# Graph attention on one core: the probability-value product in four blocks of four key tiles per pair instead of eight blocks of one to three

### Which function is being tuned?

```python
q = (x @ Wq.T + bq).reshape(b, n, H, DK).transpose(0, 2, 1, 3)      # k and v alike
logits = jnp.einsum('bhqd,bhkd->bhqk', q, k) / np.sqrt(DK)
logits = logits + jnp.log(jnp.clip(adj, ADJ_MIN, None))[:, None, :, :]
attn = jax.nn.softmax(logits, axis=-1)
out = jnp.einsum('bhqk,bhkd->bhqd', attn, v)
out = out.transpose(0, 2, 1, 3).reshape(b, n, d) @ Wo.T + bo
return _layer_norm(x + out, gamma, beta)
```

### What was edited?

The product's eight tiles per quad are issued in two blocks of four instead of five blocks (quad 1) and three (quad 0). The blocks stand in steps 3, 6, 13 and 15. The inverse's broadcast for quad 0 goes from step 14 to 15, its normalisation from step 1 to step 0 of the next pair, the statistics of the first tile from step 9 to 13, and VectorE copies half a of step 15 where it copied that of step 2.

```diff
-PV_PREV = {2: (0,), 3: (1,), 4: (2, 3, 4), 5: (5,), 7: (6, 7)}
-PV_CUR = {12: (0, 1, 2), 14: (3, 4, 5), 15: (6, 7)}
-INV_STEPS = (14, 6)
-NORM_STEPS = (1, 8)
+PV_PREV = {3: (0, 1, 2, 3), 6: (4, 5, 6, 7)}
+PV_CUR = {13: (0, 1, 2, 3), 15: (4, 5, 6, 7)}
+INV_STEPS = (15, 6)
+NORM_STEPS = (0, 8)
...
-STATS_STEPS = (9, 14)
-VECTOR_TAKES_A = (2, 10, 11, 12, 13, 14)
+STATS_STEPS = (13, 14)
+VECTOR_TAKES_A = (10, 11, 12, 13, 14, 15)
```

### What did one profiled run look like?

How to read it: one execution, slowest core, us unless ns; L and a number is a source line. 1 busy time by engine, 2 the same in 40 slices (tenths; PEclk the granted TensorE clock), 3 DMA queues, 4 the chain that set the end, 5 groups by cost and what they waited for, 6 DMA issues and landing times.

```text
span 1142.4 us, 25054 instructions
## 1 busy us (share of the span) xinstructions
PE 1092.4 (96%) x9344; PEld 790.4 (69%) x9344; DVE 1021.5 (89%) x1780; ACT 1015.6 (89%) x1812; POOL 430.6 (38%) x359
## 2 busy tenths in 40 slices
PE   6389999999999999999999999999999999999995
PEld 5267777777767777777777777777777777766663
DVE  4389999999989999999999999999999999999993
ACT  4399999999989999999999999999999999899993
POOL 3002443333444314444323444334344432344434
PEclk9699999999999999999999999999999999999998
DMA  9866689976888769976898768997589777985433
GB/s 337 325 204 207 212 281 296 297 210 198 295 269 273 230 191 310 303 226 200 268 309 278 230 202 283 303 295 220 185 310 288 245 221 221 290 237 150 143 108 83
DMA packets 157623, 277.96 MB, mean 243 GB/s; under 512 B 15680, under 2 KB 87872, under 8 KB 157504
## 3 DMA queue, kind: packets, MB, share of 16 engines
q1 hardware_dynamic: 157504, 276.36, 76.4%
HBM read 126.36 MB, written 82.84 MB: 183 GB/s over the span
## 4 chain that ended last, share of the span: by engine, by line
PE 82%; ACT 5%; DMA 4%; DVE 3%; SPq 2%; issue 2%; POOL 2%; POOLq 0%; DVEq 0%
PE ring L569 27%; PE attn L598 20%; PE score L540 18%; PE ring L479 7%; PE ring L617 5%; PE ring L490 3%; ACT neg_logits L720 3%; ACT probs_T L773 2%; SPq L332 2%; PE ring L608 2%; DMA q_parts<-q_out 1%; PE proj L479 1%; DVE turned_probs L854 1%; DMA k_stack<-k_parts 1%; DMA probs_T<-turned_probs 1%
## 5 line engine op out<-in xcount | busy, mean ns | idle before, releaser
L839 DVE CUSTOM_DVE_ANT_0 neg_logits<-score,adj_log 128x1024 f32<-128x1024 f32 x512 | 616.5, 1210 | 66.9 <-PE score L540 63.6
L720 ACT ACTIVATE neg_logits<-neg_logits,neg_max 128x1024 f32<-128x1024 f32 x512 | 592.6, 1158 | 65.3 <-DVE neg_max L839 60.2
L569 PE MATMUL ring<-ident,neg_logits 128*128 128x128 f32 x3072 | 449.9, 276 | 1.0 <-ACT probs_T L773 0.9
L569 PEld LDWEIGHTS ring<-ident,neg_logits 128*128 128x128 f32 x3072 | 357.8, 140 | 133.4 <-issue 74.3
L773 ACT COPY probs_T<-ring 128x512 f32<-128x512 f32 x576 | 318.5, 583 | 31.9 <-PE ring L569 28.5
L957 POOL TENSOR_SCALAR adj_log<-adj_log 128x1024 f32<-128x1024 f32 x64 | 177.6, 2776 | 327.0 <-DMA adj_log<-adj 327.0
L540 PE MATMUL score<-k_stack,q_early 128*128 128x512 f32 x768 | 269.5, 434 | 26.9 <-DMA k_stack<-k_parts 18.7
L598 PE MATMUL attn<-probs_T,v_sb 128*32 128x256 f32 x4096 | 273.5, 385 | 0.1
L598 PEld LDWEIGHTS attn<-probs_T,v_sb 128*32 128x32 f32 x4096 | 107.4, 109 | 92.9 <-issue 48.7
L854 DVE STREAM_TRANSPOSE turned_probs<-neg_logits 128x1024 f32<-128x1024 f32 x128 | 158.4, 1238 | 3.5 <-DMA probs_T<-turned_probs 1.9
L987 POOL COPY inv_wide<-inv_sum 128x256 f32<-128x256 f32 x64 | 25.5, 398 | 357.5 <-DVE inv_sum L861 357.5
(11 more groups left out here) (59 smaller groups left out, 837.4 us busy)
## 6 DMA issues: line engine op xcount, KB each, us to landing
probs_T<-turned_probs SPq DMA_DIRECT2D x512, 128.0 KB, 3.8
adj_log<-adj SPq DMA_DIRECT2D x64, 512.0 KB, 5.9
k_stack<-k_parts SPq DMA_DIRECT2D x32, 1024.0 KB, 7.4
k_parts<-proj_out SPq DMA_DIRECT2D x56, 512.0 KB, 5.2
q_parts<-proj_out SPq DMA_DIRECT2D x56, 512.0 KB, 5.6
q_early<-q_parts SPq DMA_DIRECT2D x32, 512.0 KB, 5.7
x_raw<-xT SPq DMA_DIRECT2D x16, 512.0 KB, 7.1
q_early<-q_parts SPq DMA_DIRECT2D x32, 256.0 KB, 2.8
```

Source lines behind the costliest of these rows:

```text
L569: mm = nc.tensor.transpose(bank[:, k * P:(k + 1) * P], neg_logits[j % LSLOTS][:, kt * P:(kt + 1) * P], ident[:])
L720: nc.scalar.activation(neg_logits[j % LSLOTS][:], neg_logits[j % LSLOTS][:], ACT.Exp, bias=neg_max[j % LSLOTS][:], scale=-1.0, accum_out=r ...
L839: nc.vector.tensor_tensor_reduce(neg_logits[j % LSLOTS][:], score[j % 2][:], adj_log[(QT * g + t) % ADJ_SLOTS][:], -1.0, NEVER, ALU.add, A ...
```

### What were the times without the change?

| | before |
|---|---|
| time, median of 3 | 1143.23 us |
| profiled execution: its own time / span | 1144.24 / 1142.4 us |
| PE busy | 1092.4 us (96%) |
| VectorE (DVE) busy | 1021.5 us (89%) |
| ScalarE (ACT) busy | 1015.6 us (89%) |
| GpSimd (POOL) busy | 430.6 us (38%) |
| mean granted TensorE clock | 0.988 |

### Did it help?

The kernel now needs 1.4% more time.

| | before | after |
|---|---|---|
| time, median of the runs | 1143.82 us (4 runs) | 1158.93 us (4 runs, 1156.9 to 1164.08) |
| ratio, 95% interval | | 1.0138, 1.0103 to 1.0172 |
| profiled execution: its own time / span | 1144.24 / 1142.4 us | 1164.08 / 1162.3 us |
| PE busy | 1092.4 us (96%) | 1078.4 us (93%) |
| DVE busy | 1021.5 us (89%) | 1025.1 us (88%) |

What follows compares the result with a forecast made beforehand. The prediction took TensorE to set the pace, until VectorE or ScalarE has no idle time left. From 1143 us it took off 37 us of visit overhead and added 15 us of waits: 1121 us, range 1106 to 1138.

Steps and rivals of the forecast that it cites:

- What bounds the kernel: Steady stretch: TensorE sets the pace, busy 200.00 of 200.00 us, with VectorE (188.37) and ScalarE (187.06) just behind.
- What the change removes: Probability-value product: four of eight visits per pair go, each costing 0.14 + 0.15 = 0.29 us; 37 us over 32 pairs.
- What is given back: Long blocks in each pair: unevenness becomes waits between TensorE, ScalarE and VectorE, 0.45 us per pair, about 15 us in all.
- The rival given: Long blocks starve VectorE and ScalarE 0.6 us each, four times per pair; pair 0.4 us longer, 1156 us; slower given 0.08.

### Why was the prediction wrong?

The changed kernel took 1158.93 us where 1121 us was predicted and 1143.82 us was the time before. Two things made it slower. The 37 us of TensorE overhead that the change removes were lost again to waits, most of them for VectorE at fixed points of each pair: a pair took 33.85 us, before 33.75 us. And at the seven batch boundaries TensorE now waits for a load of keys, which made up 9.3 us of the 15.1 us between the medians.

**What bounds the kernel.** The prediction had TensorE set the pace before the change. That holds but for a little: it had work in 200.00 of 200.00 us, and with half of VectorE's transposes of heads 4 and 5 left out the kernel before got only 0.6% faster (1137.8 us, a pair from 33.75 to 33.57 us). The length of a pair was read as 34.3 us, where an ordinary one takes 33.75 us, and ScalarE's exponential and copy as 1.9 us, where the two rows named give 1.158 + 0.583 = 1.74 us; neither decides anything.

**What the change removes.** Four of the eight blocks of the probability-value product in each pair, at 0.14 us on entry and 0.15 us in the transposes behind, 1.16 us per pair and 37 us in all. This step held: the block of four tiles takes the 1.86 us computed and the merged transposes 0.87 us. TensorE's busy time in an ordinary pair fell by less, from 33.75 to 33.02 us; the ends of matmuls are modelled in the profile, so that is the rougher measure.

**What is given back.** This is the step that failed. The prediction allowed 0.45 us per pair for unevenness, an amount with no row behind it, from the fact that VectorE had 2 us idle in each pair. Measured, an ordinary pair of the changed kernel gave back all of its 1.16 us and 0.1 us more: 33.85 us against 33.75 us. Idle time was the wrong quantity. Each engine works through a fixed sequence, and TensorE depends on two points of VectorE's in every pair: the normalisation in step 8, which the output projection needs and which VectorE does only behind the logits of the unit whose scores TensorE has just made; and the ring bank that VectorE frees for the second half of the transposes in step 12. With no matmuls of the product left in steps 7 and 12, TensorE reached both points early and lost 0.46 and 0.65 us there in the pair read closely; in the pairs between, it lost 0.46 and 0.32 us there and 0.29 us in step 5, behind ScalarE. The Trainium skill says in "PSUM — Partial Sum Buffer", section "Engine vs sequencer instructions", that the queues of VectorE and ScalarE are strictly first in, first out; the trace agrees: the normalisation started at 581.51 us, right behind the logits that began at 580.36 us.

**One limit or two.** Lifting either limit alone showed nothing: in the changed kernel, with the normalisation a step earlier the pair took 33.90 us, and with VectorE's transposes of heads 4 and 5 halved 33.84 us. With both it took 33.35 us. So at least two limits of nearly the same length held the pair. The traces show a way round through VectorE's fixed order and, in every second pair, a run of ScalarE's and VectorE's work from step 15 to step 12 in which TensorE has no part (25.5 us with the normalisation moved). Even with both edits most of the gain stays out: the kernel before with the halved transposes takes 33.57 us per pair, so that the merged blocks save 0.22 us of their 1.16. The Trainium skill's "Perfetto Trace Analysis", section "Optimization Strategies", advises to optimise the engines that hold up TensorE; here halving these transposes, which took 6% off VectorE's busy time, was worth 0.01 us per pair until the order was changed as well.

**The rival given.** The prediction named starvation of VectorE and ScalarE in the long blocks, at 1156 us, as the strongest way to the other side. Its time is near the 1159 us measured, and that is luck: VectorE was idle for 2.1 us of an ordinary pair before the change and after it, not for another 2.4 us, and the pair got 0.1 us longer, not 0.4.

**What was not in the prediction at all.** The main cause of the slowdown as measured, apart from the missing gain, is a wait for one load of keys at each of seven batch boundaries. The new keys of heads 2 and 3 may not be loaded until the old ones are used up, with the scores that TensorE makes in step 8, and they are needed for the score product made in step 15. SyncE issues the load behind four regrouping transfers and a store, 4 to 5 us after the output projection; at the longest boundary that was 1.7 us after the old keys were free.

Two things changed. TensorE was ready for the score product 14.6 us after the output projection before and is ready after 13.6 us now, with one block on the way and not two; and the same load took 10.6 us in the mean where it had taken 8.6 us. The second seems to count for more, by one profiled execution of each kernel: with only the blocks of quad 1 (heads 4 to 7) merged TensorE came as late as before, the load took 10.5 us and a boundary pair was 1.6 us longer than the others; with only those of quad 0 merged TensorE came after 13.8 us, the load took 8.9 us and a boundary pair was 0.3 us longer than the others.

At the two boundaries with the longest waits the granted clock also fell to half behind the wait, which cost about 1.5 us each. The boundary pairs went from 34.19 to 35.99 us, 12.6 us in the profiled execution. With this load left out they fell to 33.84 us and the kernel to 1149.6 us, so the load, with its wait and its traffic, is 9.3 us of the 15.1 us. Of the rest, the profile puts 4.0 us to the last batch, 2.0 us to the ordinary pairs and 1.3 us to the start, against 3 us that the boundaries cost the kernel before.

**What stays open.** Why the same load of 1 MB took 2 us longer after the change wasn't settled; the transfers were close to full at a boundary already before the change (97% of the 16 engines from 581 to 608 us). Nor was why a pair of the last batch, which has no projections, got 1.1 us longer where an ordinary one got 0.1, or which of the places in VectorE's order holds the pair once the normalisation is moved; the residual, which frees a ring bank in the same step, was not moved.

**The other moves.** The change also moved the inverse, a normalisation, statistics and a copy to other steps. With the merged blocks alone and every other piece in its old step the kernel took 1167.1 us, a ratio of 1.0187 (1.0160 to 1.0214), against 1.0138 (1.0103 to 1.0172) with them. They helped by 0.3 to 0.5 us per pair, and weren't what made the change slow.

### What carries over to other kernels?

When work that filled a step of a software pipeline is merged into another step, ask what TensorE meets in the emptied step: list the points where it waits for another in-order engine, and what stands ahead of the awaited piece on that engine. Idle time on the other engines doesn't say how much of a saving will be kept, and when two limits are nearly equal, lifting one alone proves nothing about it. Check the loads whose window ends at a fixed step as well, since they can become late in two ways, by a consumer that comes earlier and by a transfer that takes longer.

### What did the runs show of the hardware?

The cost of a visit was additive to 0.01 us. Blocks of one, two, three and four key tiles took 0.57, 1.00, 1.43 and 1.86 us, and four transposes behind them 0.58 or 0.59 us against 0.44 us.

The ordinary pairs of one execution of the changed kernel agreed within 0.04 us, and their length stayed at 33.84 us when 6% of VectorE's work was taken out. That showed only that its load was not the longest limit: with the order changed as well, the pair took 33.35 us, and 33.90 us with the order changed alone.

The same load of 1 MB, at the same place of the same kernel, took 9.6 to 12.6 us from issue to landing at the seven boundaries of one execution after the change, and 6.8 to 10.5 us before.

Behind waits of 2.41 and 2.96 us without a matmul the granted clock fell to 0.50 of full speed, and two matmuls of a score product took 0.97 and 1.22 us instead of 0.71; behind waits of 0.82 us and less at other boundaries it stayed at 1.00.
